# Pooled rows projected with the weights in their own layout, x's first loads ahead of the semaphore clears, a bias row added on VectorE

### What does this kernel compute?

```
xn = layernorm(x)
q = xn @ Wq + bq;  k = xn @ Wk + bk
q_w = softmax over s of (q @ Wqa + bqa) / 8          # one weight per row and head
pooled_q[h] = sum over s of q_w[s, h] * q[s, h, :]
qk = k * pooled_q;  k_w = softmax over s of (qk @ Wka + bka) / 8
pooled_k[h] = sum over s of k_w[s, h] * qk[s, h, :]
s = (pooled_k * q) @ Wt + bt + q
h = relu(xn @ W_fc.T) ** 2;  y = h @ W_proj.T
5 steps: mem = 0.9*mem + y - reset, spikes where mem > 1; f = mean of the spikes
out = x + s * silu(f)
```

### Which lines change?

The pooled rows are no longer turned and spread. The weights come a second time, in their own layout (a tile holds 128 rows of Wq or Wk, input by output), from f32 to bf16 by a DMA that GpSimd's queue issues; TensorE multiplies them with the unscaled pooled rows, giving every output feature for all 16 heads, and VectorE picks the column of the feature's own head. The softmax denominator is one 512-column matmul with a matrix of ones in place of 32 one-column matmuls. The stages behind move up: SK0 by 7 slots, M0 and FB by 14. The first four loads of x are issued before the other semaphores are cleared and before the barrier, and the clears are shared among four engines in place of five. Of the four bias rows that TensorE added into the last final matmuls, the two of tile 30 are added on VectorE.

```diff
-WKB0 = SQ0 + 61
-KSC0 = SQ0 + 68
+WKB0 = SQ0 + 54
+KSC0 = SQ0 + 61
 SK0 = KSC0 + 32
-M0 = SK0 + 67
+M0 = SK0 + 60
...
-        for i, n in enumerate(DMA_SEMS + ENG_SEMS):
-            (nc.tensor, nc.scalar, nc.vector, nc.gpsimd, nc.sync)[i % 5].sem_clear(sem[n])
+        first = ["x0", "x1", "x2", "x3"]
+        for n in first:
+            nc.sync.sem_clear(sem[n])
+        for gt in range(4):
+            nc.sync.dma_start((X if gt < 2 else YS)[:, (gt % 2) * 1024:(gt % 2) * 1024 + 1024],
+                              x_d[gt * 128:(gt + 1) * 128, :]).then_inc(sem[first[gt]], 16)
+        for i, n in enumerate([n for n in DMA_SEMS + ENG_SEMS if n not in first]):
+            (nc.tensor, nc.scalar, nc.vector, nc.gpsimd)[i % 4].sem_clear(sem[n])
         nc.all_engine_barrier()
...
+        WN = [XB[:, 0:1024], XB[:, 1024:2048], XB[:, 3072:4096]] + [XTM[(26 + i) % 6] for i in range(5)]
@@ GpSimd @@
+                for p, s0 in ((0, SQ0), (1, SK0)):
+                    if g == s0 + 8:
...
+                        for c in range(3):
+                            po.dma_start(WN[c], Wqk_d[8 * p + c]).then_inc(sem["wna"], 16)
+                    if s0 + 34 <= g < s0 + 39:
+                        c = g - s0 - 31
+                        po.wait_ge(sem["pool"], 32 * p + 24 + c)
+                        po.dma_start(WN[c], Wqk_d[8 * p + c]).then_inc(sem["wnb"], 16)
@@ TensorE, soft_den @@
-                for t in range(NT):
-                    ins = pe.matmul(PS[7][0:16, 0:1], ENT[:, t * 16:(t + 1) * 16], ONES[:, 0:1],
-                                    start=(t == 0), stop=(t == NT - 1))
-                ins.then_inc(sem["pet"], 1)
+                pe.matmul(PS[7][:], ONES[:], ENT, start=True, stop=True).then_inc(sem["pet"], 1)
...
-            def pool_turn(p):
...
-            def expand(p, fc):
...
+            def project(p, c):
+                if c == 0:
+                    pe.wait_ge(sem["dvt"], DVT[p + "_ptt"])
+                    pe.wait_ge(sem["wna"], 48 if p == "q" else 96)
+                if c == 3:
+                    pe.wait_ge(sem["wnb"], 80 if p == "q" else 160)
+                for fc in range(CH):
+                    ins = pe.matmul(PS[7][:, fc * 16:(fc + 1) * 16], WN[c][:, fc * 128:(fc + 1) * 128],
+                                    WXA[:, c * 16:(c + 1) * 16], start=(c == 0 and fc == 0),
+                                    stop=(c == 7 and fc == 7))
+                if c == 7:
+                    ins.then_inc(sem["pet"], 1)
@@ TensorE, final @@
-                if k >= 60:
-                    if k == 60:
+                if k >= 62:
+                    if k == 62:
                         pe.wait_ge(sem["crow"], 1)
@@ TensorE, slots @@
-                    if g == s0 + 41:
-                        pool_turn(p)
-                    if s0 + 43 <= g < s0 + 59 and (g - s0) % 2 == 1:
-                        expand(p, (g - s0 - 43) // 2)
+                    if s0 + 42 <= g < s0 + 50:
+                        project(p, g - s0 - 42)
...
-                ve.reciprocal(MX[:, 1:2], PS[7][0:16, 0:1]).then_inc(sem["dvt"], 1)
+                ve.reduce_sum(SUM, PS[7][:].rearrange("p (t h) -> p h t", h=H), axis=AX.X).then_inc(sem["dvt"], 1)
+                ve.wait_ge(sem["dvt"], DVT[p + "_dn"])
+                ve.reciprocal(SUM, SUM).then_inc(sem["dvt"], 1)
...
-            def pooled(p):
...
-            def project(p, fc):
...
             def pooled_col(p):
...
+                for hf in range(2):
+                    ps = slice(64 * hf, 64 * hf + 64)
+                    ve.tensor_tensor(dst[ps, :], PS[7][ps, hf:128:18], SUM[ps, hf:16:2], ALU.mult).then_inc(sem["dvt"], 1)
@@ VectorE, the end @@
+            for nh in range(2):
+                ve.wait_ge(sem["fmm"], 61 + nh)
+                ve.wait_ge(sem["fmul"], 59 + nh)
+                half = slice(nh * 512, (nh + 1) * 512)
+                ve.tensor_add(FT[:, half], PS[6 + nh][:], CB[:, half]).then_inc(sem["fsum"], 1)
...
-                    ve.tensor_mul(g, PS[6 + nh if t == 30 else 4 + nh][:], g).then_inc(sem["tmul"], 1)
+                    ve.tensor_mul(g, FT[:, nh * 512:(nh + 1) * 512] if t == 30 else PS[4 + nh][:], g).then_inc(sem["tmul"], 1)
```

More of the change, by code:

```diff
@@ L97 @@
 DMA_SEMS = (["li", "lc"] + [f"x{i}" for i in range(8)] + [f"w{i}" for i in range(NSTG)] + [f"v{i}" for i in range(3)]
-            + ["lw0", "lw1", "lw2", "lwk", "lq", "le", "lk0", "lk1", "lwt", "lf0", "lf1", "st_f0", "st_f1", "st_f2", "st_f3", "st_t0", "st_t1", "st_t2", "st_t3", "st_xn", "st_xt"]
+            + ["lw0", "lw1", "lw2", "lwk", "lq", "wna", "wnb", "lk0", "lk1", "lwt", "lf0", "lf1", "st_f0", "st_f1", "st_f2", "st_f3", "st_t0", "st_t1", "st_t2", "st_t3", "st_xn", "st_xt"]
             + [f"lp{i}" for i in range(6)]
@@ L111, in stage @@
     return [f"{t}_{n}" for n in names]
[L114 to L119, removed]
+PET = counts(["wqa", "rowq", "bcq"] + stage("q", ["mt", "bc", "den", "proj"])
+             + ["wkb", "rowk", "bck"] + stage("k", ["mt", "bc", "den", "proj"]))
+SOFT = ["rm", "mx", "dg", "sub", "dn", "rd", "ptt", "p0", "p1", "b"]
+DVT = counts(["wqa", "rowq", "bcq"] + stage("q", SOFT) + ["wb", "wkb", "rowk", "bck"] + stage("k", SOFT + ["pk"]))
 ACT_T = counts(["q_exp", "k_exp"])
@@ L133, in build_nc @@
     Wpr_d = nc.dram_tensor("Wproj", [NJ, 128, D], F32, kind="ExternalInput")
+    Wqk_d = nc.dram_tensor("Wqk", [16, 128, D], F32, kind="ExternalInput")
     WqkT_d = nc.dram_tensor("WqkT", [16, 128, D], F32, kind="ExternalInput")
@@ L145, in build_nc @@
     I128_d = nc.inline_tensor(np.eye(128, dtype=ml_dtypes.bfloat16), "ident128")
[L146 to L149, removed]
     with ExitStack() as ctx:
@@ L193, in build_nc @@
         WA, WB = WAB[:, 0:128], WAB[:, 128:256]
-        EM = XB[0:16, 0:1024]
-        PBF = XB[0:16, 1024:2048]
         ENT = XB[:, 2048:2560]
-        TTO = XB[:, 2560:3072]
         S3 = SC[:].rearrange("p (t h) -> p t h", h=H)
@@ L310, in load_xtm @@
                     sem[f"lp{i}"], 16)
-            for gt in range(4):
-                load_x(gt)
             for i in range(32):
@@ L363, in sync_prog @@
                     sp.dma_start(XSB, xn_d[m]).then_inc(sem["lq"], 16)
-                if g == SQ0 - 4:
-                    sp.wait_ge(sem["norm"], NT)
-                    sp.dma_start(EM, MASK_d.ap()).then_inc(sem["le"], 16)
                 for p, s0 in ((0, SQ0), (1, SK0)):
@@ L372, in sync_prog @@
                     if m < 2:
-                        sp.wait_ge(sem["pool"], 32)
+                        sp.wait_ge(sem["pet"], PET["q_proj"])
                     else:
@@ L467, in pool_prog @@
                     po.tensor_copy(HR[:, i * 1024:(i + 1) * 1024], XS[:]).then_inc(sem["wqc"], 1)
+                for p, s0 in ((0, SQ0), (1, SK0)):
+                    if g == s0 + 8:
+                        if p == 0:
+                            po.wait_ge(sem["norm"], NT)
+                        else:
+                            po.wait_ge(sem["pet"], PET["q_proj"])
+                        for c in range(3):
[4 more added lines that the diff above has]
+                        po.dma_start(WN[c], Wqk_d[8 * p + c]).then_inc(sem["wnb"], 16)
                 if g in CNT1_AT:
@@ L709, in final @@
                               HR[:, 8192 + c * 1024 + nh * 512:8192 + c * 1024 + nh * 512 + 512],
-                              start=(c == 0), stop=(c == 7 and k < 60))
-                if k >= 60:
-                    if k == 60:
+                              start=(c == 0), stop=(c == 7 and k < 62))
+                if k >= 62:
+                    if k == 62:
                         pe.wait_ge(sem["crow"], 1)
@@ L1094, in pool_out @@
                 ve.tensor_copy(WXA[:], PS[6][:, 0:128]).then_inc(sem["dvt"], 1)
-            def pooled(p):
[L1097 to L1101, removed]
-            def project(p, fc):
[L1104 to L1110, removed]
             def pooled_col(p):
                 dst, bc = (PQ, 0) if p == "q" else (PK, 8)
-                ve.wait_ge(sem["dvt"], DVT[p + "_tt71"])
-                ve.tensor_add(dst[:], SUM[:, 0:8], SUM[:, 8:16]).then_inc(sem["dvt"], 1)
-                ve.wait_ge(sem["dvt"], DVT[p + "_sum"])
+                ve.wait_ge(sem["pet"], PET[p + "_proj"])
+                ve.wait_ge(sem["dvt"], DVT[p + "_rd"])
+                for hf in range(2):
+                    ps = slice(64 * hf, 64 * hf + 64)
+                    ve.tensor_tensor(dst[ps, :], PS[7][ps, hf:128:18], SUM[ps, hf:16:2], ALU.mult).then_inc(sem["dvt"], 1)
+                ve.wait_ge(sem["dvt"], DVT[p + "_p1"])
                 ve.tensor_add(dst[:], dst[:], BCOL[:, bc:bc + 8]).then_inc(sem["dvt"], 1)
@@ L1234, in dve_prog @@
                         pool_out(p)
[L1235 to L1239, removed]
+                    if g == s0 + 50:
                         pooled_col(p)
@@ L1266, in dve_prog @@
                                      ALU.is_gt).then_inc(sem["ind"], 1)
+            for nh in range(2):
```

(9 more changed lines are left out.)

### What did one profiled run look like?

One profiled execution on the slowest core, in us unless ns is written; L12 is line 12 of the kernel. 1 busy time (PEld: TensorE's weight loads), 2 busy tenths in 40 slices (PEclk: granted clock), 3 DMA queues, 4 the chain that ended last, 5 costly groups with the idle time before them and its releaser, 6 DMA issues.

```text
span 1148.5 us, 23997 instructions; the slowest of 8 cores (1142.2 to 1148.5 us)
## 1 busy us (share of the span) xinstructions
PE 1102.4 (96%) x8198; PEld 709.1 (62%) x8338; DVE 644.6 (56%) x1123; ACT 301.1 (26%) x713; POOL 128.5 (11%) x149
## 2 busy tenths in 40 slices
PE   3998999999999999999999999999999999999997
PEld 1443466677677677666767766777655555655663
DVE  4672077686767343654444375432475776875744
ACT  2330022434343321212121212223322222222221
POOL 2666230121000000000000000000010000000000
PEclk9998999999999999999999999999999999999999
DMA  8998651674433344103525301210355555554211
GB/s 258 324 338 281 228 210 64 228 232 174 171 143 140 102 135 160 47 11 103 174 81 162 127 11 51 97 47 1 102 211 184 193 202 186 193 181 166 74 56 56
DMA packets 53064, 169.55 MB, mean 148 GB/s; under 512 B 6338, under 2 KB 6466, under 8 KB 52434
## 3 DMA queue, kind: packets, MB, share of 16 engines
q1 hardware_dynamic: 40352, 124.31, 33.1%
q0 software_dynamic: 7552, 26.74, 6.1%
q10 hardware_dynamic: 5042, 16.96, 3.7%
HBM read 127.61 MB, written 40.37 MB: 146 GB/s over the span
## 4 chain that ended last, share of the span: by engine, by line
PE 93%; DVE 3%; issue 2%; DMA 1%; ACT 0%; DVEq 0%; SPq 0%; ACTq 0%
PE PS L558 33%; PE PS L570 33%; PE PS L708 9%; PE PS L538 5%; PE PS L525 3%; PE PS L679 2%; PE PS L496 1%; PE PS L597 1%; PE PS L645 1%; DVE SMF L988 1%; PE PS L664 1%; PE PS L516 1%; DMA X<-x 1%; DVE HR L1175 0%; PE PS L722 0%
## 5 line engine op out<-in xcount | busy, mean ns | idle before, releaser
L558 PE MATMUL PS<-XNF,AB 128*128 128x256 bf16 x3584 | 464.0, 273 | 0.0
L570 PE MATMUL PS<-AB,RBH 128*128 128x512 bf16 x1688 | 438.9, 379 | 6.7 <-issue 0.6
L558 PEld LDWEIGHTS PS<-XNF,AB 128*128 128x128 bf16 x3584 | 350.6, 98 | 134.3
L1201 DVE TENSOR_TENSOR RBH<-RBH 128x256 bf16<-128x256 f32 x448 | 194.5, 435 | 349.3 <-ACT RBH L946 347.0
L946 ACT ACTIVATE RBH<-PS 128x256 f32<-128x256 f32 x448 | 171.7, 384 | 664.9 <-PE PS L558 657.8
L570 PEld LDWEIGHTS PS<-AB,RBH 128*128 128x128 bf16 x1792 | 161.5, 97 | 135.4 <-issue 10.5
L1056 DVE SCALAR_TENSOR_TENSOR CNT<-YS,CNT 128x1024 bf16<-128x1024 f32 x104 | 127.4, 1225 | 0.0
L708 PE MATMUL PS<-HR 128*128 128x512 bf16 x482 | 114.7, 379 | 1.6
L708 PEld LDWEIGHTS PS<-HR 128*128 128x128 bf16 x512 | 49.9, 98 | 47.6 <-issue 0.5
L430 POOL DMA_DIRECT2D cnt_scratch<-CNT x22 | 11.9, 542 | 495.2 <-DVE CNT L1056 495.2
L538 PE MATMUL PS<-AB,HR 128*128 128x512 bf16 x250 | 57.4, 389 | 2.4 <-ACT X L827 1.1
(11 more groups left out here) (140 smaller groups left out, 654.7 us busy)
## 6 DMA issues: line engine op xcount, KB each, us to landing
X<-x SPq DMA_DIRECT2D x60, 512.0 KB, 4.3
AB<-Wfc SPq DMA_DIRECT2D x32, 512.0 KB, 11.5
out<-X POOLq DMA_DIRECT2D x30, 512.0 KB, 3.3
AB<-Wproj SPq DMA_DIRECT2D x26, 512.0 KB, 11.0
HR<-xn_scratch SPq DMA_DIRECT2D x16, 512.0 KB, 5.4
xtm_scratch<-XT ACTq DMA_DIRECT2D x13, 512.0 KB, 3.8
cnt_scratch<-CNT POOLq DMA_DIRECT2D x26, 256.0 KB, 3.2
HR<-cnt_scratch SPq DMA_DIRECT2D x26, 256.0 KB, 4.5
```

The source lines that it names most:

```text
L558: ins = pe.matmul(PS[4 + j % 2][:, 0:256], fc_cols(j, c), xnf(b)[:, c * 256:(c + 1) * 256], start=(c == 0), stop=(c == 7))
L570: ins = pe.matmul(PS[2 * t + nh][:], h2[:, t * 128:(t + 1) * 128], AB2[:, j * 1024 + nh * 512:j * 1024 + (nh + 1) * 512], start=(j == 0), ...
L1201: ve.tensor_mul(h2_slot(g), rr, rr).then_inc(sem["sqr"], 1)
```

### What were the times without the change?

| what | before |
|---|---|
| time, median of 3 runs | 1149.62 us (1147.42 to 1151.53) |
| the profiled execution's own time | 1150.07 us |
| span of its slowest core (core 4) | 1148.5 us |
| spans of the eight cores | 1142.2 to 1148.5 us |
| granted clock of TensorE, mean of each core | 0.996 to 0.999 |
| TensorE busy | 1102.4 us, 96% |
| VectorE busy | 644.6 us, 56% |
| ScalarE busy | 301.1 us, 26% |
| GpSimd busy | 128.5 us, 11% |
| TensorE's share of the chain that ended last | 93% |
| DMA | 169.55 MB, 148 GB/s over the span |

### Faster or slower?

Run time went down by 1.1%.

| | before | after |
|---|---|---|
| time, median of 4 runs | 1148.82 us (1147.42 to 1151.53) | 1136.51 us (1135.91 to 1137.09) |
| ratio after / before | | 0.9891, 95% interval 0.9879 to 0.9903 |
| the profiled execution's own time | 1150.07 us | 1136.04 us |
| span of its slowest core | 1148.5 us (core 4) | 1134.4 us (core 1) |

The account below looks back on a forecast made before the run. TensorE, busy for 96% of the span and 93% of the last-ending chain, was taken as the bound. 14.1 us removed less 3.4 and about 0.6 added nets 10.1; 1149.6 - 10.1 - 2 = 1137.5 us, range 1132 to 1144.

Parts of the forecast that it names:

- TensorE's queue in the slots: TensorE's pooling and projection: pairs 10.2, turns 1.3, old denominators 1.9 us removed; projecting matmuls 3.4, new denominators about 0.6 us added.
- VectorE off the path: In the projection, VectorE loses its multiply passes over the weights, but is not on the chain there: no gain counted.
- The start: At the kernel's start, x's first load issued before the clears starts up to some 3.5 us sooner; 2 us counted.
- The bias row: At the end, two of four bias matmuls leave TensorE, 0.7 us; VectorE's add should hide behind TensorE's count sums.
- The other side: Five late weight loads per phase reach TensorE late: 11 us lost in each, about 1159 us; slower by over 0.3%: 0.04.

### Why was the prediction right, and where its terms were off?

The change made the kernel 12.3 us faster, 1148.8 to 1136.5 us, and 1137.5 us was forecast. The main cause is that TensorE, which is busy for 96% of the span and had made up 93% of the chain that ended last, has less to run. Sixteen pairs of 512-column matmuls, which spread the pooled rows over 128 partitions (the expanding pairs), are gone. Put back into the new kernel, as work that nobody waits for or reads, sixteen such pairs made its slots (the stretch from the first to the last 256-column matmul) 10.0 us longer. The new projection with its denominators and earlier stages, but with the start and the bias rows of before, shortened the slots from 977.4 to 967.2 us.

- **TensorE's queue in the slots.** The prediction took the pairs at 10.2 us, the eight matmuls that turn the pooled rows around at 1.3 us in the two phases, the softmax denominators at 1.9 us, and set 3.4 us for the new projecting matmuls and 0.6 us for the new denominators against them: 9.4 us. The slots lost 9.6 us. The pairs were priced with what they did to the next group of matmuls (0.11 us each), and that was right: by their columns alone, 0.43 us a pair, they would have made 6.9 us. Two waits were missed and nearly cancel, which is luck: 1.3 us gained where TensorE's wait for the row maximum of the second softmax fell from 2.0 to 0.7 us, since that left the slot in which VectorE copies y, and 1.0 us lost where the pooling now waits for VectorE's sum and reciprocal of the denominators. With them the measured rows nearly add up: 10.0 for the pairs, 1.3 for the turns, 1.5 for the denominators and 1.3 for the row maximum, less 3.2 for the projecting matmuls and 1.0 for the reciprocal, are 9.9 us. The Trainium skill ("TensorE: Matmul & The Clock Gate", section "Back-to-back issue gap") gives about 60 cycles as the spacing of isolated matmuls of 1 to 64 columns and 518 for 512 columns, that is 25 and 216 ns at 2.4 GHz; the trace agrees, with eight 16-column matmuls in 0.18 us (23 ns each) and eight of 512 columns in 1.73 us (216 ns each), at a granted clock of 0.996 to 0.999, and not with the 131 ns that the section sets for 512 columns in a sustained stream.
- **VectorE off the path.** The prediction said that VectorE's lost multiply passes give nothing. With these passes cut to an eighth of their columns in the old kernel, the time was 1148.87 us, a ratio of 0.9998 (0.9987 to 1.0008): right.
- **The start.** Forecast 2 us, with x's loads up to 3.5 us sooner. They start 2.6 us sooner, and the load on the chain also takes less time (6.31 against 7.66 us); it is x's second load, not the first as the prediction read it. Kernels with x ahead of the clears reach the slots 2.4 us sooner in the mean of four profiles against four, and 2.9 us sooner if an estimate of what TensorE's clock cost on the way is taken off. With the start alone undone the kernel took 1138.92 us, 2.4 us more, but only 1.3 us more by the ratios to the old kernel, and the intervals of these overlap. A single pair of profiles shows 3.9 us: the way to the first slot spreads by 5 to 7 us over the cores, in good part because the granted clock fell from 2.4 to 1.2 GHz for a few us on some of them and not on others (1.00 from 80 to 100 us on three cores of each kernel, 0.83 to 0.91 on the others). The size is known to about 1 us only.
- **The bias row.** The prediction had it save 0.7 us and hide on VectorE. TensorE saves 0.84 us, but the adds delay VectorE's multiplies and GpSimd's add behind them, and 0.25 us comes back at the end.
- **What was missed.** The end of the kernel became 1.3 us longer by GpSimd alone. The step that failed is that GpSimd's sixteen new loads were only asked whether they come in time; nothing was set for what they leave behind. GpSimd's last drain, which sets the end, grew from 5.32 to 6.62 us, and with sixteen loads in SyncE's queue in place of these it was 5.31 us again.
- **The other side.** The feared 11 us a phase, for five late loads in series at 4.8 us each, did not come. Each load did take about as long (3.6 to 6.6 us from issue to landing on the eight cores), but the loads go into five different buffers, one issue a slot, and overlap: the last of the first phase was issued 14 us before it was needed. The 38.5 us that GpSimd waited for eight loads in the old kernel came from one buffer that was loaded and cast in turn, so it gives the time of one load but not of five that overlap.

The terms as measured, 9.6 + 2.4 + 0.6 - 1.3 = 11.3 us, stand beside 12.3 us from the times, whose interval (0.9879 to 0.9903) is 11.1 to 13.9 us. That the forecast comes within 1 us of the measured time is partly luck: it missed two waits and the drain, of 1.0 to 1.3 us each, and two of the three cancel. What is left open: a difference of 0.6 us in the slots between kernels with the early start (967.8 us) and with the late one (967.2 us).

### What carries over to other kernels?

When one engine runs without a break, price a change by what the chain of waits shows for the removed group and for the group behind it, not by the busy share and not by columns alone; then look at which slot each small piece falls into, since moving one off a slot where its helper engine is busy was worth 1.3 us by itself. Before moving loads into GpSimd's queue, look at what ends last: here sixteen of them, issued some 500 us and more before the end, lengthened GpSimd's last drain by 1.3 us. Take stages that spread from core to core, such as the first 140 us here, from several profiles and not from one pair, and look at the granted clock of each core there first.

### What did the runs show of the hardware that was not expected?

GpSimd's drain at the end of the program ended 5.31 to 5.32 us after GpSimd's last add with 64 DMAs in its queue (the kernel before, its variant with narrow multiplies, and the new kernel with sixteen loads moved to SyncE) and 6.62 us after it with 80 (the kernel after and the four others that keep the loads in that queue), alike on all eight cores of each: 0.08 us for each of the 16. If every DMA counts alike, an estimate from these two counts, 64 of them make up 5.2 us, nearly all of the shorter drain. Only these two counts were run, and the sixteen loads that were added or moved are also the ones that cast, so count and cast are not told apart.

VectorE's add of two SBUF tiles takes more than twice as long while GpSimd adds. In the end of the kernel after (timeline: start us, us, engine, line, operation) the same operation takes 1.69 us beside GpSimd's add and 0.69 us after it, while an operation that reads one tile from PSUM takes 0.69 us beside it:

```profile
1125.26 2.34 POOL L485 TENSOR_TENSOR X<-X,XT 128x1024 f32<-128x1024 f32 x1 [23.29 <-DVE XT L1266]
...
1125.66 0.69 DVE L1266 TENSOR_TENSOR XNP<-PS,XNP 128x512 f32<-128x512 f32 x1 [0.62 <-ACT XNP L978]
1126.46 1.69 DVE L1272 TENSOR_TENSOR X<-XNP,X 128x512 f32<-128x512 f32 x1
...
1128.86 0.69 DVE L1272 TENSOR_TENSOR X<-XNP,X 128x512 f32<-128x512 f32 x1
```

In the kernel before the add takes 1.44 us beside GpSimd's. In both kernels it ends 0.55 to 0.56 us after GpSimd's add, though it ran beside it for 1.14 us after and 0.88 us before: of this overlap VectorE lost 1.00 and 0.75 us.

The Trainium skill ("GPSIMD Engine Reference", section "Key points") says that GpSimd shares its SBUF interfaces with VectorE and contends with VectorE instructions that have two SBUF inputs; this trace agrees.
